# Causal attention on one core: scores computed three pairs ahead, row maxima transposed two pairs ahead, six stack buffers

### What is the reference?

```python
scores = jnp.einsum('bhqd,bhkd->bhqk', q, k) * scale      # first attention: - slopes * rel
scores = jnp.where(causal_mask, jnp.finfo(scores.dtype).min, scores)
weights = jax.nn.softmax(scores, axis=-1)
out = jnp.einsum('bhqk,bhkd->bhqd', weights, v)
...
ctx = _causal_attn(q, k, v)                               # second attention
q2 = conv_out.transpose(0, 2, 1).reshape(b, s, NUM_HEADS, HEAD_DIM)
ctx2 = _causal_attn(q2, k, v)                             # third: q from a convolution of ctx
```

### What does the change do?

- `AHEAD` goes from 2 to 3: scores of three pairs ahead of the first body, and in body u those of u+3.
- `TURN` = 2: body u transposes the maxima of u+2, and the DMA of max rows goes out a pair earlier as well. Two are transposed ahead of the first body.
- `BUFS` goes from 4 to 6 for the q and k stacks; the value buffers stay at four (`VBUFS`). The constant rows of all six stacks are loaded in the stage before.
- The loops are written flat, without the added constants on semaphores that let every wait have the same form.

```diff
-BUFS = 4
+BUFS = 6
+VBUFS = 4
...
-    AHEAD = 2
-    STEP = 8
+    AHEAD = 3
+    TURN = 2
...
             sp.wait_ge(stored, n_stored)
             for u in range(BUFS):
-                load(0, u)
-            max_rows(0, 0)
-            body(0, 0, STEP, first=True)
...
+                load(u)
+            for u in range(TURN):
+                max_rows(u)
+            for u in range(PAIRS):
+                if u + TURN < PAIRS:
+                    max_rows(u + TURN)
+                for n, x in enumerate(late):
+                    if u == 2 * n + 3:
+                        sp.wait_ge(late_split, n + 1)
+                        x.store(sp, 1, late_stored)
+                if u + BUFS == HEADS and late:
+                    sp.wait_ge(late_stored, n_late)
+                if u + BUFS < PAIRS:
+                    sp.wait_ge(scoreT_done, (u + 1) * NG)
+                    load(u + BUFS)
+                store(u)
...
+            def turn_max(u):
+
+                pe.wait_ge(parts_done, u + 1)
+                if u >= TURN:
+                    pe.wait_ge(ctx_done, u - TURN)
                 if u:
-                    pe.wait_ge(ctx_done, base + u)
+                    pe.wait_ge(rows_done, u)
                 nc.tensor.transpose(turned_max, parts[:, u % 2, :], ident_b).then_inc(turned, 1)
...
+            for u in range(AHEAD):
+                for g in range(QT):
+                    if g == 2 and 0 < u <= TURN:
+                        turn_max(u - 1)
+                    scores(u, g)
+            for n in range(LAG):
+                scoresT(0, n)
+            for n in range(PAIRS * NG):
+                u, g = divmod(n, NG)
+                if g == 2 and u + TURN < PAIRS:
+                    turn_max(u + TURN)
+                if u + AHEAD < PAIRS and g < QT:
+                    scores(u + AHEAD, g)
+                if n + LAG < PAIRS * NG:
+                    scoresT(*divmod(n + LAG, NG))
+                if g + 1 in BURST_AT:
+                    pv(u, BURST_AT.index(g + 1))
...
                 for g in range(QT):
                     if u < PAIRS:
-                        row_max(0, u, g)
-                    if g == 2 and 0 < u <= PAIRS:
-                        take_rows(0, u - 1)
+                        row_max(u, g)
+                    if g == 2:
+                        if 0 < u <= TURN:
+                            take_rows(u - 1)
+                        if u >= AHEAD and u - AHEAD + TURN < PAIRS:
+                            take_rows(u - AHEAD + TURN)
```

More of the change, by code:

```diff
@@ L881, in attention_stage @@
         parts, rows_m = s.sb("parts", [P, 2, P], BF16), s.sb("rows_m", [3 * QT, 2, P], BF16)
-        prob, vh, ctx = s.sb("prob", [P, SLOTS, CH]), s.sb("vh", [P, BUFS, VW]), s.sb("ctx", [P, 2, CTX_COLS])
+        prob, vh, ctx = s.sb("prob", [P, SLOTS, CH]), s.sb("vh", [P, VBUFS, VW]), s.sb("ctx", [P, 2, CTX_COLS])
         stack_in = [s.sem(f"stack_in{i}") for i in range(BUFS)]
@@ L895, in attention_stage, with load @@
         block = s.block()
[L897 to L902, removed]
         @block.sync
         def _(sp):
-            def load(base, u):
-                at = base * HD + u * HD
+            def load(u):
                 sp.dma_start(qs[u % BUFS][0:QROWS, :],
-                             q_dram[bass.ds(at * 3, 3 * HD), :].unsqueeze(0).to_broadcast([3, 3 * HD, SEQ])
+                             q_dram[u * 3 * HD:(u + 1) * 3 * HD, :].unsqueeze(0).to_broadcast([3, 3 * HD, SEQ])
                              ).then_inc(stack_in[u % BUFS], 16)
-                k = k_dram[bass.ds(at * KPARTS, 3 * HD), :]
+                k = k_dram[u * KPARTS * HD:u * KPARTS * HD + 3 * HD, :]
                 sp.dma_start(ks[u % BUFS][0:QROWS, :],
@@ L917, in load, with max_rows @@
                     sp.dma_start(qs[u % BUFS][QROWS:rows, :],
-                                 alibi_q[bass.ds(base * ALIBI + u * ALIBI, ALIBI), :]).then_inc(stack_in[u % BUFS], 16)
-            def max_rows(base, u):
-                sp.wait_ge(rows_done, base + u + 1)
+                                 alibi_q[u * ALIBI:(u + 1) * ALIBI, :]).then_inc(stack_in[u % BUFS], 16)
+            def max_rows(u):
+                sp.wait_ge(rows_done, u + 1)
                 sp.dma_start(qs[u % BUFS][MAX_ROW:P, :].rearrange("r (q t) -> r q t", t=P),
@@ L924, in max_rows, with store @@
                              rows_m[:, u % 2, :]).then_inc(row_in[u % BUFS], 16)
[L926 to L945, removed]
+            def store(u):
+                sp.wait_ge(ctx_done, u + 1)
+                sp.dma_start(ctx_dram[u * P:(u + 1) * P, :], ctx[:, u % 2, :]).then_inc(ctx_stored[u % 2], 16)
@@ L947, in _ @@
             sp.wait_ge(stored, n_stored)
             for u in range(BUFS):
-                load(0, u)
-            max_rows(0, 0)
-            body(0, 0, STEP, first=True)
-            for it in range(1, PAIRS // STEP):
-                body(it * STEP, it, STEP if it + 1 < PAIRS // STEP else 0)
+                load(u)
[14 more added lines that the diff above has]
+                store(u)
@@ L954, in _ @@
             for i in range(2):
-                sp.wait_ge(ctx_stored[i], PAIRS // 2 * 16 + 16)
+                sp.wait_ge(ctx_stored[i], PAIRS // 2 * 16)
         @block.gpsimd
@@ L959, in _, with mask_diagonal @@
             step = Steps(pool, pool_step)
-            def mask(u, g):
-                pool.wait_ge(exp_done, u * NG + g + 1 + 2)
+            def mask_diagonal(u, g):
+                pool.wait_ge(exp_done, u * NG + g + 1)
                 tile = prob[:, (u * NG + g) % SLOTS, :].rearrange("p (t q) -> p t q", q=P)
@@ L968, in take_v @@
             def take_v(u):
-                if u >= BUFS:
-                    pool.wait_ge(pv_done, BURSTS * (u - BUFS + 1) + 4)
-                nc.gpsimd.tensor_copy(vh[:, u % BUFS, :], v_tok[:, u // HEADS, u % HEADS, :, :]).then_inc(v_taken, 1)
+                if u >= VBUFS:
+                    pool.wait_ge(pv_done, BURSTS * (u - VBUFS + 1))
+                nc.gpsimd.tensor_copy(vh[:, u % VBUFS, :], v_tok[:, u // HEADS, u % HEADS, :, :]).then_inc(v_taken, 1)
             def split_max(u):
@@ L996, in _ @@
             pool.wait_ge(cleared, 2)
-            split_max(0)
-            split_max(1)
+            for u in range(AHEAD):
+                split_max(u)
             for u in range(PAIRS):
-                mask(u, 0)
-                mask(u, 1)
+                mask_diagonal(u, 0)
+                mask_diagonal(u, 1)
                 if u + 1 < PAIRS:
@@ L1013, in _, with scores @@
             pe.wait_ge(cleared, 2)
-            def scores(base, it, u, g):
+            def scores(u, g):
                 n, qt = u * QT + g, ORDER[g]
@@ L1019, in scores @@
                 if g == 0:
-                    pe.wait_ge(stack_in[u % BUFS], it * (STEP // BUFS * n_in) + (u // BUFS + 1) * n_in)
+                    pe.wait_ge(stack_in[u % BUFS], (u // BUFS + 1) * n_in)
                 if g % 2 == 0 and n >= 2:
-                    pe.wait_ge(max_done, base * QT + n - 1)
+                    pe.wait_ge(max_done, n - 1)
                 if g % 2 and n >= 4:
-                    pe.wait_ge(max_done, base * QT + n - 3)
+                    pe.wait_ge(max_done, n - 3)
                 width = (qt + 1) * P
@@ L1030, in scores, with scoresT @@
                 last.then_inc(score_done, 1)
-            def turn_max(base, u):
-                pe.wait_ge(parts_done, base + u + 1)
+            def turn_max(u):
+                pe.wait_ge(parts_done, u + 1)
+                if u >= TURN:
+                    pe.wait_ge(ctx_done, u - TURN)
                 if u:
-                    pe.wait_ge(ctx_done, base + u)
+                    pe.wait_ge(rows_done, u)
                 nc.tensor.transpose(turned_max, parts[:, u % 2, :], ident_b).then_inc(turned, 1)
-            def scoresT(base, it, u, g):
+            def scoresT(u, g):
                 n = u * NG + g
                 if g == 0:
-                    pe.wait_ge(row_in[u % BUFS], it * (STEP // BUFS * 16) + (u // BUFS + 1) * 16)
-                pe.wait_ge(exp_done, base * NG + n + 1)
+                    pe.wait_ge(row_in[u % BUFS], (u // BUFS + 1) * 16)
+                if n >= 2:
+                    pe.wait_ge(exp_done, n - 1)
                 t = 0
@@ L1049, in scoresT, with pv @@
                 last.then_inc(scoreT_done, 1)
-            def pv(base, u, k, more):
-                pe.wait_ge(exp_done, base * NG + u * NG + FIRST[k + 1] + 2)
+            def pv(u, k):
+                pe.wait_ge(exp_done, u * NG + FIRST[k + 1])
                 if k == 0:
[L1054 to L1057, removed]
+                    pe.wait_ge(masked, u * 2 + 2)
+                    pe.wait_ge(v_taken, u + 1)
+                    pe.wait_ge(rows_done, min(u + TURN + 1, PAIRS))
+                    if u:
+                        pe.wait_ge(ctx_done, u)
                 for kt, qt in BURST[k]:
@@ L1061, in pv @@
```

(42 more changed lines are left out.)

### What does the profiler show before the change?

One profiled execution on the slowest core, in us unless ns is written; L12 is line 12 of the kernel. 1 busy time (PEld: TensorE's weight loads), 2 busy tenths in 40 slices (PEclk: granted clock), 3 DMA queues, 4 the chain that ended last, 5 costly groups with the idle time before them and its releaser, 6 DMA issues. The chain is left out here.

```text
span 2127.9 us, 33710 instructions
## 1 busy us (share of the span) xinstructions
PE 1796.1 (84%) x12659; PEld 906.2 (43%) x12659; DVE 1222.3 (57%) x2376; ACT 860.9 (40%) x1466; POOL 330.2 (16%) x770
## 2 busy tenths in 40 slices
PE   6799999966877887769998687999379999599996
PEld 3344444422333334435554433444245555255554
DVE  3433333347998995467885411112747887288883
ACT  2122222245222212336776132333127777167773
POOL 0011111110000000033222011121014223033231
PEclk8799999977998997779999689999669999799998
DMA  5250000000000000113111353000023111121111
GB/s 180 39 119 1 0 0 0 1 0 0 0 0 0 0 0 0 50 55 98 64 61 48 107 110 41 0 0 0 9 73 102 62 62 54 55 68 65 61 64 56
DMA packets 85109, 91.09 MB, mean 43 GB/s; under 512 B 10410, under 2 KB 64044, under 8 KB 84052
## 3 DMA queue, kind: packets, MB, share of 16 engines
q1 hardware_dynamic: 84948, 88.94, 14.6%
HBM read 64.61 MB, written 23.72 MB: 42 GB/s over the span
## 5 line engine op out<-in xcount | busy, mean ns | idle before, releaser
L1103 ACT ACTIVATE att_prob<-att_scoresT 128x512 f32<-128x512 f32 x864 | 474.5, 596 | 228.1 <-PE att_scoresT L1046 214.0
L1137 DVE CUSTOM_DVE_ANT_0 att_masked_row<-att_wide,mask 128x640 bf16<-128x640 f32 (+3 forms) x384 | 392.7, 1023 | 90.8 <-PE att_wide L1029 90.2
L1046 PE MATMUL att_scoresT<-a_qs,a_ks 128*128 128x128 bf16 (+3 forms) x1824 | 330.5, 270 | 19.1 <-DMA a_qs<-att_rows_m 11.8
L392 PE MATMUL moe_down<-moe_hid,m_moe_down 128*128 128x512 f32 x512 | 261.8, 598 | 0.0
L1061 PE MATMUL att_out<-att_prob,att_vh 128*9 128x128 f32 x6912 | 225.4, 274 | 2.9 <-ACT att_prob L1103 2.9
L1137 DVE CUSTOM_DVE_ANT_0 att_masked_row<-att_narrow,mask 128x128 bf16<-128x128 f32 (+3 forms) x384 | 187.2, 487 | 66.7 <-PE att_narrow L1029 66.7
L445 DVE TENSOR_TENSOR moe_hid<-moe_relu,moe_up 128x512 f32<-128x512 f32 x128 | 87.9, 687 | 224.4 <-ACT moe_relu L413 224.4
L1029 PE MATMUL att_wide<-a_ks,a_qs 125*128 125x512 bf16 (+3 forms) x768 | 208.8, 354 | 0.0
L1046 PEld LDWEIGHTS att_scoresT<-a_qs,a_ks 128*128 128x128 bf16 x1824 | 135.8, 98 | 155.1 <-ACT att_prob L1103 47.8
L1061 PEld LDWEIGHTS att_out<-att_prob,att_vh 128*9 128x9 f32 x6912 | 169.9, 90 | 33.6 <-issue 20.3
L458 POOL TENSOR_TENSOR x<-x,moe_wout 128x512 f32<-128x512 f32 x64 | 83.9, 1311 | 644.8 <-DVE moe_wout L427 373.1
(11 more groups left out here) (279 smaller groups left out, 1968.3 us busy)
## 6 DMA issues: line engine op xcount, KB each, us to landing
moe_comb<-comb SPq DMA_DIRECT2D x16, 1024.0 KB, 25.0
a_qs<-q_parts SPq DMA_DIRECT2D x96, 144.0 KB
a_ks<-k_parts SPq DMA_DIRECT2D x96, 144.0 KB
ctx<-att_ctx SPq DMA_DIRECT2D x96, 128.0 KB, 4.2
k_parts<-a_k_parts SPq DMA_DIRECT2D x20, 256.0 KB, 3.7
q_parts<-a_q_parts SPq DMA_DIRECT2D x18, 256.0 KB, 3.2
m_moe_up<-in_moe_up SPq DMA_DIRECT2D x2, 2048.0 KB, 10.0
m_moe_down<-in_moe_down SPq DMA_DIRECT2D x2, 2048.0 KB, 14.5
```

The lines of the kernel that those rows point to most:

```text
L392: ins = nc.tensor.matmul(down[:, e % 2, :], w_down[:, k * P:(k + 1) * P], hid[:, k % (2 + LAG), :], start=c == 0, stop=c == FC - 1)
L1046: last = nc.tensor.matmul(st[:, n % 2, t * P:(t + q1 - q0) * P], ks[u % BUFS][:, kt * P:(kt + 1) * P], qs[u % BUFS][:, q0 * P:q1 * P], sta ...
L1103: nc.scalar.activation(prob[:, n % SLOTS, :], st[:, n % 2, :], ACT.Exp).then_inc(exp_done, 1)
L1137: nc.vector.tensor_tensor_reduce(masked_row[:, n % ROWS, 0:(qt + 1) * P], ps[:, 0:(qt + 1) * P], mask[:, SEQ - (qt + 1) * P:SEQ], -1.0, FL ...
```

### What were the times without the change?

| | before |
|---|---|
| median time of three runs | 2124.52 us |
| profiled execution, its own time | 2129.67 us |
| its span | 2127.9 us |
| mean granted TensorE clock | 0.909 |
| PE busy | 1796.1 us (84%) |
| DVE busy | 1222.3 us (57%) |
| ACT busy | 860.9 us (40%) |
| POOL busy | 330.2 us (16%) |

### Faster or slower?

The kernel now needs 1.7% more time.

The changed kernel took 2159.97 us, the median of four runs (2156.82 to 2165.36), against 2124.36 us for the kernel before: 1.0174 times as long, 95% interval 1.0149 to 1.0199. The forecast was 2131 us with a range to 2140; the time lies outside it. Slower, which had been given a chance of 0.60, is what came, but by 36 us and not by 6.

The account below looks back on a forecast made before the run. TensorE, with the exponentials it waits for, was taken to set the even part's 7.17 us per pair. 17.7 + 1 - 8 = +10.7 us, cut to about +6 by a small even-part gain: 2131 us, range 2120 to 2140.

Parts of the forecast that it names:

- about +1 us for loading two more stacks: Loading of the q and k stacks: two more stacks were put at about +1 us, in the sum for all three attentions.
- 17.7 us for a third pair of scores: Three attentions together: +5.9 us each, from a third pair costing about 6.4 less 0.5 given back at the end.
- The price of the third pair of scores: Before the first body, TensorE and VectorE working in turns: a third pair of scores costs about 6.4 us per attention.
- a wait of 0.6 us that was to go: Start of an attention: the 0.6 us wait before the first transposed scores, counted within the 8 us won.
- The 0.5 us per attention that one more pair without scores was to give back at the end: End of an attention: one more pair runs without scores, 6.65 us instead of 7.17, giving back 0.5 us.
- The gain in the first pairs: First pairs, max rows late behind late stores: stalls won, 8 us for three attentions with the wait before first transposed scores.
- the argument: Even part: an earlier first group only lengthens the wait for ScalarE's exponential; no gain per pair expected, at most 0.1 us.
- 4.8 us for the even part (96 pairs at 0.05 us): Even part: some small gain of 0.05 us in each of 96 pairs, bringing the sum from +10.7 to about +6.
- The rival by which 18 us would come back here: Even part: late max rows do hold it; 0.2 us in each of 90 pairs return, about 2117 us; no own chance.
- the latter stays: Even part: the transpose's wait for GpSimd's parts stays, since scores and transpose both move by one pair; no size given.

### Why was the prediction wrong?

**The main cause of the 36 us is the two added stacks, not the deeper pipeline.** A kernel with six stacks, but scores only two pairs ahead and maxima turned one pair ahead, took 41 us longer than the kernel before; the whole change takes 36 us longer. The stacks cost in two places, while q, k and v are made and at the start of an attention, and both times because their transfers are slow and stand ahead of transfers that something waits for.

**The step that failed: "about +1 us for loading two more stacks".** It was a guess without a row behind it, for the sum of three attentions. Measured alone the two stacks cost 41 us. That the kernel would be slower was right, and the chances leaned that way, but for another reason than the one that came: the forecast of +6 us was made of 17.7 us for a third pair of scores. What the stacks cost, and where:

- The constant rows of the two stacks are issued on SyncE ahead of the stores of k and q, for which the attention waits. The stretch from first constant row to first stack load grew from 26.2 to 36.1 us in the first attention and from 28.6 to 36.2 in the second: 17.5 us, some 4.4 us per stack and attention. Issues of such rows lasted 4.3 and 4.4 us where those of the first stacks last 0.3, while the DMA engines moved 25 GB/s at a share of 0.07 and, for the last 4 us before the stores of k were issued, all compute engines stood still. What makes them slow is the shape: with the 53 rows of each q stack loaded as 48 and 5 rows and nothing else changed, the kernel took 0.9992 times the kernel before instead of 1.0174 times, and the stretch fell to 15.6 and 26.3 us. That is more than the stacks had added, since the kernel before loads four stacks in the same shape. The Trainium skill says in "DMA: Bandwidth & Descriptors", section "Why a DMA increments its semaphore by 16 and not by 1", that such a transfer uses the largest number of engines up to 16 that divides the size of the slowest dimension on both sides; for 53 rows that is one engine, and for 48 rows sixteen. The trace agrees with the share of 0.07 and the run with what it gave back.
- The first loads of all stacks are issued ahead of the first max rows, and the first transposed scores need these. With four stacks they came 19.2 us after the first load, with six 27.0 us (+23.6 us over three attentions), and with six but only two pairs of scores still 26.9 us, with TensorE waiting 9.07 us for the max rows in the first attention. In the changed kernel the max rows of the first pair were ready at 941.38 us, issued at 944.05, when SyncE was through with the stack loads, and used at 953.39. By the same section of the Trainium skill a stack load of q or k, whose source has three as its slowest dimension and whose target has 72 rows, uses three engines. The traces agree with 76 GB/s at a share of 0.20, but no run here changed that shape.

With both moved out of the way (the constant rows and loads of the last two stacks issued behind the first max rows, the same bytes moved) the kernel took only 1.0029 times the kernel before, +7 us. So slow as they are, these transfers cost by their place in the queue.

**The price of the third pair of scores was near, but it hides.** The forecast was 6.4 us per attention before the first exponential, less a wait of 0.6 us that was to go: 5.8 us. With five stacks, where no max rows are waited for, the start grew by 24.33 - 19.16 = 5.2 us. With six stacks the max rows land later than the scores are done, and a third pair adds 0.1 us to the start (27.0 against 26.9). So the largest term of the forecast's sum, 17.7 us, is not in the 36 us, and adding a right price of the stacks to it would have forecast too much. The scores and the transfers run side by side, and the later of both counts. The 0.5 us per attention that one more pair without scores was to give back at the end came as 0.6 us.

**The gain in the first pairs was forecast nearly rightly.** Pauses of the first pairs, where max rows come behind late stores, were put at 8 us for all three attentions, with the wait before the first transposed scores. From first to last context the three attentions became 10.6 us shorter, of which 1.7 us belong to the pair without scores at the end and 8.9 to the pauses. That this comes from the maxima being turned two pairs ahead is shown by turning them one pair ahead with five stacks: among the first pairs waits for max rows of up to 1.5 us and context distances of up to 8.80 us were back.

**The even part gained nothing, as the argument had it, but not in the way it said.** The argument was that the first group of transposed scores would come earlier and the wait for the exponential behind it grow. In the trace the wait for the DMA of max rows lost its name, but the gap in front of the weight load is 0.37 us where it was 0.39, the wait for the exponential is 0.19 us where it was 0.18, and the distance between contexts stayed 7.15 us. That the exponential is what hides the gain is not shown. The sum had still taken 4.8 us for the even part (96 pairs at 0.05 us), against its own argument; none of it came. The rival by which 18 us would come back here did not happen. The argument also missed that 7.15 us is not a floor: the kernel with scores three pairs ahead, maxima turned one pair ahead and five stacks ran at 7.02 us, with a wait for max rows of 0.43 us in front of a weight load of the transposed scores, and without the transpose's wait of 0.49 us for GpSimd. The prediction had said that the latter stays, which held in the changed kernel; why it went in the other is open.

**The flat loops** were rightly left out of the sum: alone they gave 0.9997.

**Part of the difference of the two profiled executions is scatter.** The changed part began 4.7 us later in the profiled execution after than before, in code that is the same. With the loops written flat and nothing else changed it began at 891.4 us, and the whole execution was as long as before.

### What carries over to other kernels?

Here a deeper ring of buffers was paid at the start of the stage, once per stage: read in the timeline what the queue has to issue before the first transfer that somebody waits for, and put first loads of later buffers behind that one. Where an issue on SyncE lasts microseconds instead of 0.3 us, as here, look at the transfers before it: compare GB/s and DMA share in that stretch, and if a single engine works, look at the number of rows. Terms at the start of a stage that run side by side on different engines (here the loads, and scores with maxima) did not add: 5.2 us and 7.7 us alone made 7.9 together.

### What did the runs show of the hardware?

Splitting each transfer of 53 rows of 2 KB into 48 and 5 rows took the DMA from 53 to 162 GB/s between the first constant row and the stores of k in the first attention (from lows of 25 in the one, and up to 189 over 5 us in the other) and some 39 us (1.0174 - 0.9992 = 1.8%) off the kernel, at the price of one more issue of 0.3 us per stack. The kernel before had the same transfers, four ahead of each of two attentions, and so carried part of this loss already: its stretch was 26.2 us in the first attention, against 15.6 us with six stacks and the rows split. That kernel with the rows split was not run.
